# Two edits to a fused attention and convolution block: Newton's rounds in seven GpSimd operations, and the values per window on two 64-wide column tiles

**Profiler page.** How to read it: one execution, slowest core, us unless ns; L and a number is a source line. 1 busy time by engine, 2 the same in 40 slices (tenths; PEclk the granted TensorE clock), 3 DMA queues, 4 the chain that set the end, 5 groups by cost and what they waited for, 6 DMA issues and landing times.

```text
span 3489.4 us, 154043 instructions
## 1 busy us (share of the span) xinstructions
PE 3214.1 (92%) x64139; PEld 2700.3 (77%) x64139; DVE 2902.3 (83%) x6143; ACT 2450.3 (70%) x5473; POOL 2295.0 (66%) x3683
## 2 busy tenths in 40 slices
PE   2899999999999999999999999999999999999996
PEld 1678778778878778878778878778878778788785
DVE  5688888888888888888888888888888888888885
ACT  1777777777767777777777767777767777777772
POOL 4476666776666776666766666766667766657764
PEclk9999999999999999999999999999999999999998
DMA  2112211222211222211222211222111222112111
GB/s 59 37 45 53 49 43 48 51 51 53 50 41 48 51 51 53 51 40 48 52 49 53 49 41 48 49 52 52 45 45 47 51 52 50 43 45 51 33 36 36
DMA packets 352643, 165.99 MB, mean 48 GB/s; under 512 B 148048, under 2 KB 351952, under 8 KB 351952
## 3 DMA queue, kind: packets, MB, share of 16 engines
q1 hardware_dynamic: 351952, 156.13, 18.4%
HBM read 53.31 MB, written 51.38 MB: 30 GB/s over the span
## 4 chain that ended last, share of the span: by engine, by line
PE 58%; DVE 17%; POOL 12%; issue 9%; ACT 2%; SPq 1%; DMA 0%; DVEq 0%; POOLq 0%; ACTq 0%
PE conv_ps L997 15%; PE qkv_ps L879 11%; PE scores_ps L892 8%; PE probsT_ps L903 7%; PE attn_ps L916 5%; PE attn_ps L920 4%; PE misc_ps L968 4%; DVE s_sb L750 4%; DVE plane_lo L762 3%; POOL s_sb L435 3%; PE misc_ps L959 2%; DVE s_max L755 2%; PE misc_ps L965 2%; POOL plane L462 2%; POOL gn_t L419 1%
## 5 line engine op out<-in xcount | busy, mean ns | idle before, releaser
L435 POOL TENSOR_TENSOR s_sb<-s_sb,s_max 113x392 f32<-113x392 f32 x1024 | 959.6, 937 | 1019.5 <-DVE s_max L755 1018.8
L497 ACT COPY probsT<-probsT_ps 128x392 f32<-128x392 f32 x1024 | 495.1, 483 | 365.6 <-PE probsT_ps L903 348.7
L490 ACT ACTIVATE probs<-s_sb 113x392 f32<-113x392 f32 x1024 | 553.2, 540 | 174.6 <-POOL s_sb L435 172.1
L462 POOL TENSOR_TENSOR plane<-x_n 128x224 f32<-128x224 f32 x896 | 640.7, 735 | 18.7
L903 PE MATMUL probsT_ps<-ident,probs 113*128 113x113 f32 x4096 | 587.8, 266 | 70.0 <-ACT probsT L497 70.0
L755 DVE TENSOR_REDUCE s_max<-s_sb 113x8 f32<-113x392 f32 x1024 | 574.5, 561 | 35.2
L750 DVE TENSOR_TENSOR s_sb<-scores_ps,bias 113x392 f32<-113x392 f32 x1024 | 565.7, 552 | 36.7 <-PE scores_ps L892 29.8
L558 ACT COPY v<-qkv_ps 64x256 f32<-64x256 f32 (+2 forms) x1280 | 390.2, 324 | 217.9 <-PE qkv_ps L879 211.9
L903 PEld LDWEIGHTS probsT_ps<-ident,probs 113*128 113x128 f32 x4096 | 434.6, 142 | 125.8 <-ACT probs L490 84.3
L997 PE MATMUL conv_ps<-plane_hi,wc_hi 128*128 128x224 f16 x2688 | 487.1, 264 | 24.4 <-DVE conv_y L824 20.3
L997 PE MATMUL conv_ps<-plane_hi,wc_lo 128*128 128x224 f16 x2688 | 480.6, 262 | 0.0
(11 more groups left out here) (138 smaller groups left out, 6364.6 us busy)
## 6 DMA issues: line engine op xcount, KB each, us to landing
x_in<-in_x_dram SPq DMA_DIRECT2D x224, 224.0 KB, 3.1
recip_wide<-recip SPq DMA_DIRECT2D x1024, 49.0 KB
out_dram<-x_out SPq DMA_DIRECT2D x224, 224.0 KB, 2.3
x<-in_L_conv_w_dram SPq DMA_DIRECT2D x1, 576.0 KB
x<-L_conv_pruning_mask_dram SPq DMA_DIRECT2D x1, 576.0 KB
x_n<-_conv_rel_pos_table_dram SPq DMA_DIRECT2D x14, 10.7 KB
x_n<-in_mask_dram SPq DMA_DIRECT2D x1, 196.0 KB
plane<-n_L_conv_qkv_weight_dram SPq DMA_DIRECT2D x1, 192.0 KB
```

What stands on the lines that cost most here:

```text
L435: nc.gpsimd.tensor_tensor(s, s, top, ALU.subtract).then_inc(sub_ready, 1)
L462: last = nc.gpsimd.tensor_tensor(plane[:, t % 2, j], *sums[j])
L490: nc.scalar.activation(probs[0:QP, slot % 2, :, :, 0:N], s_sb[0:QP, slot % 4], ACT.Exp)\
L497: nc.scalar.copy(probsT[:, g % PT_SLOTS], probsT_ps[:].rearrange("p (w n) -> p w n", n=ODD)[:, :, 0:N])\
```

**Starting point.**

| | before |
|---|---|
| median of three runs | 3491.44 us |
| profiled execution: time, span | 3491.2 us, 3489.4 us |
| TensorE busy | 3214.1 us (92%), 64139 matmuls |
| VectorE busy | 2902.3 us (83%) |
| ScalarE busy | 2450.3 us (70%) |
| GpSimd busy | 2295.0 us (66%) |
| mean granted TensorE clock | 0.981 |

**Reference program.**

```python
x = x + window_attention(_gn(x), qkv_weight, qkv_bias, proj_weight, proj_bias, rel_pos_table)
x = x + conv3x3(_gn(x), w)                       # x is (32, 56, 56, 128)

def _gn(v, G=32, eps=1e-05):                     # per image and group of 4 channels
    m, s = jnp.mean(g, axis=(1, 2, 4)), jnp.var(g, axis=(1, 2, 4))
    return ((g - m) / jnp.sqrt(s + eps)).reshape(v.shape)

def window_attention(x, ...):                    # 7x7 windows, shifted by 3, 8 heads of 16
    x = jnp.roll(x, (-3, -3), axis=(1, 2))
    x = windows of 49 tokens                     # 64 per image, 8 rows of 8
    q, k, v = x @ qkv_weight.T + qkv_bias
    attn = softmax(q * hd ** -0.5 @ k.T + rel_pos_bias + mask)
    return roll_back((attn @ v) @ proj_weight.T + proj_bias)
```

**Modification.** Newton's round becomes two `tensor_scalar` operations with per-partition operands in place of four `tensor_tensor` ones, and the shift one in place of two: seven operations a norm instead of fourteen. The values of a row become one job instead of two. It makes each of the eight windows by itself: for each of the three products there are two matmuls with the window's 64 padded tokens as stationary, one to PSUM partitions 0 to 63 with the weights of even heads, one to 64 to 127 with those of odd heads, each with 64 moving columns. That is 48 matmuls of 128x64 by 64 columns in place of 27 with 128 moving columns. ScalarE copies the values in two operations of 512 columns in place of five of 64 to 256. The fourth unit of a row has no q, k or v job.

```diff
+QKV_JOBS = 3
...
-                tt = nc.gpsimd.tensor_tensor
+                ts = nc.gpsimd.tensor_scalar
...
-                    then(tt(gn.t[:], gn.y[:], gn.y[:], ALU.mult))
-                    then(tt(gn.t[:], gn.t[:], gn.half[:], ALU.mult))
-                    then(tt(gn.t[:], gn.t[:], three_halves[:], ALU.add))
-                    then(tt(gn.y[:], gn.t[:], gn.y[:], ALU.mult))
-                then(tt(gn.shift[:], gn.kept_out[:], gn.mean[:], ALU.subtract))
-                tt(gn.shift[:], gn.shift[:], gn.y[:], ALU.mult).then_inc(gn.ready, 1)
+                    then(ts(gn.t[:], gn.y[:], gn.y[:], gn.half[:], ALU.mult, ALU.mult))
+                    then(ts(gn.y[:], gn.t[:], three_halves[:], gn.y[:], ALU.add, ALU.mult))
+                ts(gn.shift[:], gn.kept_out[:], gn.mean[:], gn.y[:], ALU.subtract, ALU.mult).then_inc(gn.ready, 1)
...
-                    if live(i, 0 if r < ROWS - 1 else 1):
+                    if j < QKV_JOBS and live(i, 0 if r < ROWS - 1 else 1):
...
-                            parts = ([(0, 4, 0, 0), (0, 4, 1, 1)] if j == 2 else
-                                     [(0, 4, 4, 0), (0, 3, 5, 1), (3, 1, 0, 1)])
-                            vals = qkv_ps[:].rearrange("p (w a e d) -> p w a e d", w=NWIN // 2, e=2, d=HD)
-                            for b, n, w0, e in parts:
+                            vals = qkv_ps[:].rearrange("p (w a d) -> p w a d", w=NWIN, d=HD)
+                            for e in range(2):
                                 half = slice(ODD * e, ODD * e + ODD)
-                                last = nc.scalar.copy(v[half, slot, w0:w0 + n, :, e * HD:(e + 1) * HD],
-                                                      vals[half, b:b + n, :, e, :])
+                                last = nc.scalar.copy(v[half, slot, :, :, e * HD:(e + 1) * HD], vals[half])
...
-                    runs = [(b * C, slice(0, 128), (j - 2) * 4 + b) for b in range(4)]
-                    if j == 3:
-                        runs[3:] = [(3 * C, slice(0, ODD), NWIN - 1), (3 * C, slice(ODD, 128), 0)]
-                    for col, parts, w in runs:
-                        at, width = (row * NWIN + w) * ODD, parts.stop - parts.start
-                        hi, lo = (t[:].rearrange("p w n -> p (w n)")[:, at:at + width] for t in (tok_hi, tok_lo))
-                        last = three(qkv_ps[parts, col:col + C],
-                                     ((hi, wT_hi[:, 2, :]), (lo, wT_hi[:, 2, :]), (hi, wT_lo[:, 2, :])))
+                    w_hi, w_lo = (t[:, 2, :].rearrange("p (a e d) -> p a e d", e=2, d=HD) for t in (wT_hi, wT_lo))
+                    for w in range(NWIN):
+                        hi, lo = (t[:, row * NWIN + w, :] for t in (tok_hi, tok_lo))
+                        for n, (tokens, weights) in enumerate(((hi, w_hi), (lo, w_hi), (hi, w_lo))):
+                            for e in range(2):
+                                half = slice(ODD * e, ODD * e + ODD)
+                                last = mm(qkv_ps[half, w * ODD:(w + 1) * ODD], tokens, weights[:, :, e, :],
+                                          start=(n == 0), stop=(n == 2))
```

More of the change, by code:

```diff
@@ L414, in then @@
                     ins.then_inc(gn.newton, 1)
-                    pool.wait_ge(gn.newton, img * (4 * NEWTON + 1) + done[0])
+                    pool.wait_ge(gn.newton, img * 2 * NEWTON + done[0])
                 pool.wait_ge(gn.ready_steps, (img + 1) * 3)
                 for _ in range(NEWTON):
-                    then(tt(gn.t[:], gn.y[:], gn.y[:], ALU.mult))
-                    then(tt(gn.t[:], gn.t[:], gn.half[:], ALU.mult))
-                    then(tt(gn.t[:], gn.t[:], three_halves[:], ALU.add))
-                    then(tt(gn.y[:], gn.t[:], gn.y[:], ALU.mult))
-                then(tt(gn.shift[:], gn.kept_out[:], gn.mean[:], ALU.subtract))
-                tt(gn.shift[:], gn.shift[:], gn.y[:], ALU.mult).then_inc(gn.ready, 1)
+                    then(ts(gn.t[:], gn.y[:], gn.y[:], gn.half[:], ALU.mult, ALU.mult))
+                    then(ts(gn.y[:], gn.t[:], three_halves[:], gn.y[:], ALU.add, ALU.mult))
+                ts(gn.shift[:], gn.kept_out[:], gn.mean[:], gn.y[:], ALU.subtract, ALU.mult).then_inc(gn.ready, 1)
             pool.wait_ge(setup_done, 1)
@@ L539, in body @@
                     r, j = divmod(u, PAIRS)
-                    if live(i, 0 if r < ROWS - 1 else 1):
-                        number, slot = (i * ROWS + (r + 1)) * 4 + j, (r + 1) % 2
+                    if j < QKV_JOBS and live(i, 0 if r < ROWS - 1 else 1):
+                        number, slot = (i * ROWS + (r + 1)) * QKV_JOBS + j, (r + 1) % 2
                         act.wait_ge(qkv_ready, number + 1)
@@ L565, in body @@
                         act.wait_ge(gn1.applied, (i + 1) * ROWS + row + 1)
-                        need(act, qkv_ready, (i * ROWS + row + 1) * 4)
+                        need(act, qkv_ready, (i * ROWS + row + 1) * QKV_JOBS)
                         nc.scalar.copy(
@@ L886, in scores @@
                 if pair == 0:
-                    pe.wait_ge(qkv_free, (i * ROWS + r) * 4 + 2)
+                    pe.wait_ge(qkv_free, (i * ROWS + r) * QKV_JOBS + 2)
                 need(pe, biased, g)
@@ L911, in values @@
                 pe.wait_ge(probsT_sb, (row + 1) * PAIRS)
-                pe.wait_ge(qkv_free, (row + 1) * 4)
+                pe.wait_ge(qkv_free, (row + 1) * QKV_JOBS)
                 need(pe, o_ready, row)
@@ L928, in qkv @@
                 row = (r + 1) % ROWS
-                number = (i * ROWS + (r + 1)) * 4 + j
+                number = (i * ROWS + (r + 1)) * QKV_JOBS + j
                 need(pe, qkv_free, number)
@@ L1014, in body @@
                     conv(i, u, 1)
-                    if live(i, 0 if u // PAIRS < ROWS - 1 else 1):
+                    if u % PAIRS < QKV_JOBS and live(i, 0 if u // PAIRS < ROWS - 1 else 1):
                         qkv(i, u)
```

**Estimate beforehand.** The prediction took TensorE to bound the kernel; about 100 us from the values and 80 us from Newton made 180 us, less 20 to 30 us given back through VectorE, for 3335 us, range 3240 to 3430 us.

**After the run.** Run time went down by 1.6%.

The changed kernel takes 3435.64 us, the median of four runs (3430.28 to 3437.67), against 3489.67 us for the kernel before over all its runs beside it: a ratio of 0.9843, with a 95% interval of 0.9821 to 0.9865. That is 54 us faster. The forecast was 3335 us, or 155 us faster, and the time lies just outside its range of 3240 to 3430 us.

What follows compares the result with a forecast made beforehand.

Steps and rivals of the forecast that it cites:

- 80 us for Newton: GpSimd's norm chains: seven fewer operations save about 2 us for each of 64 norms; a good half of TensorE's waits returns.
- 100 us for the values: TensorE's values' matmuls over 256 rows: a saving taken between 50 us and 210 us.
- That TensorE bounds the kernel, so that its time comes off the end: TensorE, busy 92% of the span: time saved on the values shortens the kernel until VectorE, busy 2902 us, is in the way.
- VectorE's order as a loss: At 98.5 us an image with VectorE busy for 88, its own order and waits give back 20 to 30 us.
- The price of the values' job: TensorE's new 48-matmul job: 1.28 us if 32-column load time sets the price, 0.64 us if column tiles overlap fully.
- ScalarE has fewer copies, and loses nothing: ScalarE's copies of the values: fewer of them, at no loss; no size given.
- the two waits that it priced: TensorE's waits for probabilities behind Newton's rounds: 21.3 and 19.3 us in 1000 us, some 136 us in all.
- The way to the slower side: Values on TensorE: 48 matmuls keep 55 ns, job 2.64 us, 300 us more, about 3710 us; slower by over 0.5%: chance 0.06.

**Why the prediction was right about the side and wrong about the size.**

**The main cause.** The change is 54 us faster because of Newton's rounds alone: with only them the kernel took 3406.05 us, 86 us less than before, about half of it by shorter norm chains and half by fewer drops of TensorE's clock. The other part of the change, the values on two column tiles in one job, costs: alone it took 3503.39 us, 0.3% more than before, and on top of Newton's rounds 30 us more than they alone. The prediction summed 80 us for Newton and 100 us for the values and took 20 to 30 us off. (Below, an image is one period of the pipeline, 32 units; before the change it takes 105.1 us in the steady stretch, not 104.)

**That TensorE bounds the kernel, so that its time comes off the end: the step that failed.** It was read from TensorE's 92% of the span and from a chain of nearly nothing but matmuls between 1500 and 1530 us. That stretch is true for its own rows of windows, and unit 5 of an image did go from 6.29 to 5.38 us. But the change took 4.7 us an image off TensorE, and beside Newton's rounds alone the image did not get shorter at all. Three things took the saving, and each can be sized, as estimates from the images' lengths:

- *Stretches with other limits.* With the same 48 matmuls in two jobs, and counting only images in which TensorE's clock stays up, the image fell by 1.3 us (some 40 us in all) of the 3.8 us that TensorE was spared. Units 18 to 21 and 23 keep their length to 0.02 us whatever the values' job is; with two jobs VectorE is busy for 19.7 of the 21.0 us of units 18 to 23. In units 9 to 13 GpSimd is busy for 15.2 of 16.1 us. The other side was tried too: 89 us less work for VectorE brought 66 us, and 130 us less for TensorE (two of the three products left out) brought 51. In that second pair part of the difference is the clock, and with less work for VectorE GpSimd's busy time also fell by 81 us, so it is the units' lengths, more than the totals, that show it.
- *The burst.* All 48 matmuls in one job, and ScalarE's copies behind it in one unit, cost 38 us against the same matmuls in two jobs; in images without a clock drop it is 1.5 us each, 47 us in all.
- *TensorE's clock.* Between 300 and 3300 us the change has 16 drops to 1.2 GHz in units 11 and 12, which Newton's rounds alone do not have. An image with one takes 103.8 us, one without 102.5 us in the same trace: 1.3 us each, about 21 us in all. TensorE's longest pause between two matmuls' starts in units 9 to 13 is 1.75 us in most images, against 1.2 us with the new rounds alone.

So 40 us gained, 47 us lost to the burst and 21 us to the clock leave a loss of 28 us, and 30 us were measured. The prediction did name VectorE's order as a loss, but at 20 to 30 us and from its total of 88 us an image, not from the stretches in which it has hardly a gap.

**The price of the values' job: inside the bounds, and better than taken.** The prediction had 0.64 us (tiles overlap fully) to 1.28 us (weights of 64 columns load one after the other) and took about 1.1. It takes 0.88 us. The right price would have made the forecast worse, since 0.59 us a row by 256 rows is 151 us and not 100.

**"ScalarE has fewer copies, and loses nothing": wrong.** ScalarE's work for the values did fall, from 390 to 297 us. But its program is in order, and two copies of 0.58 us in one unit stand ahead of an exponential whose input is ready: in the traced row it starts 0.86 us late. With the same matmuls and the copies spread over two jobs the kernel took 3397.5 us, 38 us less than the change. Moving only one of the two copies a unit later won back about half of that. The other half is put down to TensorE's 0.9 us in one unit, ahead of the transposes and of the convolution tile's end; no run moved that alone.

**Newton: the right sum for the wrong reasons.** The prediction took 2 us a norm off the chain and expected 80 us, about half of what it priced the waits at. With the new rounds alone 86 us went, but a norm's chain lost only 0.7 us at one norm and 1.0 us at the other: an operation with two steps takes 340 ns where one with one step takes 190, which the prediction named as a possibility and did not price. Nor did the two waits that it priced go by half: they were 21.3 and 19.3 us in 1000 us and are still 15.0 and 16.5 us (and over the span they come to 142 us, not 136). What filled the sum up is the clock. Before, TensorE's wait in unit 25 was followed in most images by a stretch at 1.2 GHz, with 132 us at that level in the whole run; with Newton's rounds alone it was 40 us, all of it at the start and the end. In the kernel before, units 25 to 27 take 14.8 us in the 22 images with such a drop and 12.9 us in the 7 without, behind the same wait: 1.9 us each, 42 us in all. So about half of the 80 us forecast came from a source that the prediction did not have, and that the sum came out right is luck. TensorE: Matmul & The Clock Gate, Part 1, in the Trainium skill, says that an idle TensorE falls to 1.2 GHz and activity brings 2.4 GHz back; by that rule, the trace agrees: it shows these two levels, and idle time ahead of every drop in unit 25.

**The way to the slower side** was each of 48 matmuls keeping 55 ns, 3710 us. That did not come. The values' half was slower by itself for another reason, the burst, which the prediction did not consider.

What stays open: why the same wait is followed by a drop in one image and not in the next, and why a pause of 1.75 us between starts in unit 11 is often followed by a drop in the change while one of 2.2 us in unit 25 is not. The length of one wait alone does not decide it, so whether another kernel would meet these drops is not known. They also blur the measured differences: beside the old rounds the values' half costs 0.3% and beside the new ones 1.0%, while in images without a drop it costs 0.2 us of an image both times. Only three images stand behind one of these two numbers.

**What to carry to other kernels.**

A chain of nothing but matmuls over one stretch says what bounds that stretch; before pricing a saving per row of work, look at the stretches of one whole period and ask in each which engine has no gaps. When jobs are merged to save work on an engine off the bound, price the longest piece that now stands ahead of something urgent in an in-order program, not the sum. And a wait that is a little shorter can be worth more than its length where TensorE's clock falls behind it, as less work for TensorE can be worth less than its length where it lengthens a wait: compare periods with and without a drop within one trace.

**What the runs showed of the hardware.**

- Two column tiles overlap, but not fully. Two fp16 matmuls of 128x64 by 64 columns, one on either half of PSUM's partitions, follow the next two after 31 to 35 ns in the timeline, each with a weight load of its own; one of 128x128 by 128 columns follows the next after some 55 ns. So 24 pairs took 0.88 us. That it is not full overlap is an estimate: 32-wide stationaries on four column tiles follow each other after 13.3 ns (64 in 0.86 us), by which a pair of 64-wide ones would take 27 ns. The Trainium skill, in TensorE: Matmul & The Clock Gate, section Back-to-back issue gap, puts the isolated gap for 1 to 64 columns at about 25 ns; two in a row would take 50 by that, and the trace shows a pair in less, so they do overlap here.
- A drop of TensorE's clock to 1.2 GHz can be priced within one trace. In the kernel before the same wait of 2.1 us is followed by a drop in 22 images and by none in 7, and a drop costs 1.9 us. With that wait at 1.7 us no image between 300 and 3300 us had one there.
- On GpSimd a one-column multiplication takes 190 ns and 75 ns pass to the next one behind a semaphore; with two steps and operands from memory it takes 340 ns and 80 to 90 ns. Joining two operations saved 0.1 us, a fifth, not a half.
- GpSimd's small operations are held up by some of VectorE's. The timeline of the kernel before, first VectorE, then GpSimd:

```profile
1500.83 0.62 DVE L762 TENSOR_TENSOR plane_lo<-plane,plane_hi 128x448 f16<-128x448 f32 x1
1501.36 0.56 DVE L750 TENSOR_TENSOR s_sb<-scores_ps,bias 113x392 f32<-113x392 f32 x1
```

```profile
1500.83 0.66 POOL L419 TENSOR_TENSOR gn_t<-gn_y 128x1 f32<-128x1 f32 x1
1501.57 0.19 POOL L420 TENSOR_TENSOR gn_t<-gn_t,gn_half 128x1 f32<-128x1 f32 x1
```

  The multiplication that meets VectorE's subtraction of two SBUF tensors takes 0.66 us and ends as that ends; the next, beside an addition with one input in PSUM, takes its 0.19 us. SBUF — State Buffer, section Who interferes with whom, in the Trainium skill, says that a VectorE instruction with two SBUF inputs contends with a GpSimd instruction that reads SBUF; by that rule, the trace agrees. Over the whole trace of the kernel before, the 30 one-column operations that start beside this subtraction take 652 to 664 ns, and those beside VectorE's addition with an input in PSUM 189 to 195 ns. It is also why the attention norm's chain (4.62 us) is longer than the other (3.68 us) for the same fourteen operations: three of them take 464, 658 and 450 ns on average there, and the rest the usual 190.
